# Layer 0's output kept in PSUM as layer 1's first copy, low parts on GpSimd, layer 2's sums on VectorE

## The edit

- From the fourth step (s >= 3) ScalarE writes the hidden rows of layer 0 back into `Z0` in PSUM, both halves, after it has read the direct rows; VectorE's products of tiles 0 to 7 of layer 1 read them there. `hs[0:64, ..., 0]` is still written, as the source of the second copy, which now takes three DMAs.
- The low parts of cut tiles below 8 in these steps are made by GpSimd.
- Layer 2 is passed through relu in one ScalarE instruction a step, and summed by one VectorE instruction a step.
- The lists of tiles change: which are cut (9 of 16 in these steps, 8 before; 6 in the third step), single tiles instead of pairs, and tiles 0 to 7 all ahead of the next step's layer 0 from the fourth step on.
- The ring of plain tiles has eight places instead of four. Loads of fields 4 to 7 move one step earlier, several offsets in the list change, and the warm-up multiplies 12 times 256 columns of another tile instead of 3 times 512, from an earlier load on.

```diff
-L0_UNITS = ((0, 2, PLAIN), (FOLD, 1, CUT), (3, 2, PLAIN))
+L0_SHORT = ((0, 2, PLAIN), (FOLD, 1, CUT), (3, 2, PLAIN))
+L0_UNITS = ((0, 1, PLAIN), (1, 1, PLAIN), (FOLD, 1, CUT), (3, 1, PLAIN), (4, 1, PLAIN))
...
+L1_THIRD = ((0, 1, PLAIN), (1, 1, PLAIN), (2, 1, CUT), (3, 1, PLAIN), (8, 1, PLAIN), (9, 1, CUT), (10, 1, CUT),
+            (11, 1, PLAIN),
+            (4, 1, CUT), (12, 1, PLAIN), (5, 1, PLAIN), (13, 1, PLAIN), (6, 1, PLAIN), (14, 1, CUT),
+            (7, 1, PLAIN), (15, 1, CUT))
-L1_UNITS = ((0, 1, PLAIN), (1, 1, CUT), (2, 1, PLAIN), (3, 1, CUT),
-            (8, 1, PLAIN), (9, 1, CUT), (10, 2, PLAIN),
-            (4, 1, CUT), (5, 1, CUT), (6, 1, PLAIN), (7, 1, CUT),
-            (12, 2, PLAIN), (14, 1, CUT), (15, 1, CUT))
+L1_UNITS = ((0, 1, CUT), (1, 1, PLAIN), (2, 1, CUT), (3, 1, PLAIN), (4, 1, CUT), (5, 1, PLAIN), (6, 1, PLAIN),
+            (7, 1, PLAIN),
+            (14, 1, CUT), (15, 1, CUT), (12, 1, PLAIN), (13, 1, PLAIN),
+            (8, 1, CUT), (9, 1, CUT), (10, 1, CUT), (11, 1, CUT))
...
-WARM_UP = 3
+WARM_UP = 12
...
-    RING, NRAW, NGATH = [4, 4], 3, 4
-    BY_ACT = 3
+    RING, NRAW, NGATH = [8, 4], 3, 4
+    BY_ACT = R.index(ROWS) + 1
+    CUTS = [q for q in range(len(SEQ)) if KIND[q] == CUT]
+    OF_POOL = [SEQ[q][0] == 1 and SEQ[q][1] >= BY_ACT and SEQ[q][2] < NX for q in CUTS]
...
-    ACT_Z0, ACT_Z1, ACT_R, ACT_SUM = 3, 3, 6, 6
+    ACT_Z0, ACT_DIRECT = 3, [2, 2, 4]
+    ACT_Z1 = [3, 5] + [4] * (STEPS - 2)
+    ACT_SUM = [6, 6] + [5] * (STEPS - 2)
+    ACT_R = [7, 10] + [13] * (STEPS - 2)
...
-                pool.wait_ge(h_ready, 2 * (s + 1))
+                pool.wait_ge(h_source, s - BY_ACT + 1)
                 w = WIDE[s]
-                for to, first, n in ((0, TURN, P - TURN), (P - TURN, 0, TURN)):
+                for to, first, n in ((TURN, 0, H), (0, TURN, TURN), (P - TURN, 0, TURN)):
...
+            def low_parts(s):
+                for nth, q in enumerate(CUTS):
+                    if SEQ[q][1] == s and OF_POOL[nth]:
+                        pool.wait_ge(high_done, nth + 1)
+                        place, w = nth % RING[CUT], WIDE[s]
+                        nc.gpsimd.tensor_tensor(low[:, place, 0:w], raw[:, nth % NRAW, 0:w],
+                                                high[:, place, 0:w].bitcast(f32), ALU.subtract)\
+                            .then_inc(low_done[1], 1)
...
+            def hidden_upper(s):
+                w = WIDE[s]
+                act.wait_ge(direct_ready, s - BY_ACT + 1)
+                nc.scalar.activation(Z0[H:O, 0:w], Z0[0:H, 0:w], ACT.Relu, bias=bias_sb[0:H, B_0:B_0 + 1])
+            def hidden_source(s):
+                w = WIDE[s]
+                wait_product(act, END[1][s - 2])
+                nc.scalar.activation(hs[0:H, s % 2, 0, 0:w], Z0[0:H, 0:w], ACT.Relu,
+                                     bias=bias_sb[0:H, B_0:B_0 + 1]).then_inc(h_source, 1)
+            def hidden_lower(s):
+                w = WIDE[s]
+                nc.scalar.activation(Z0[0:H, 0:w], Z0[0:H, 0:w], ACT.Relu, bias=bias_sb[0:H, B_0:B_0 + 1])\
+                    .then_inc(v1_ready, 1)
...
-            def finish_layer2(s, g):
-
+            def finish_layer2(s):
                 act.wait_ge(s_done, s + 1)
-                at = FIRST[s] // J
-                nc.scalar.activation(r2[32:32 + J, g * D:(g + 1) * D], S[0:J, g * D:(g + 1) * D], ACT.Relu,
-                                     bias=bias_sb[0:J, B_2:B_2 + 1], accum_out=rs[32:32 + J, at + g:at + g + 1])\
-                    .then_inc(rs_ready, 1)
+                if s:
+                    act.wait_ge(rs_ready, s)
+                qw = WIDE[s] // J
+                nc.scalar.activation(r2[32:32 + J, 0:qw], S[0:J, 0:qw], ACT.Relu,
                                      bias=bias_sb[0:J, B_2:B_2 + 1]).then_inc(r_ready, 1)
...
-                if layer and t == 0:
+                if layer and t == 0 and s >= BY_ACT:
+                    dve.wait_ge(v1_ready, s - BY_ACT + 1)
+                elif layer and t == 0:
                     dve.wait_ge(h_ready, 2 * (s + 1))
...
+                other = y[:, slot, 0:w] if not layer else Z0[:, 0:w] if s >= BY_ACT and t == 0 else hs[:, slot, t, 0:w]
...
+            def sum_layer2(s):
+                dve.wait_ge(r_ready, s + 1)
+                at = FIRST[s] // J
+                nc.vector.tensor_reduce(rs[32:32 + J, at:at + GROUPS[s]],
+                                        r2[32:32 + J, 0:WIDE[s] // J].rearrange("p (b d) -> p b d", d=D),
                                         AX.X, ALU.add).then_inc(rs_ready, 1)
...
-                    nc.tensor.matmul(S[:, :], wf_b[:, 0, :], w0_b[:, :, :].rearrange("p t o -> p (t o)"),
+                    nc.tensor.matmul(S[:, 0:2 * P], ring_sb[:, 0:P], ring_sb[:, 0:2 * P],
                                      start=True, stop=True)
...
-            pe.wait_ge(w0_in, 16 * 4)
+            pe.wait_ge(ring_in, 16)
             keep_warm(WARM_UP)
```

More of the change, by code:

```diff
@@ L68, in units_of @@
     if layer:
-        units = L1_FIRST if s == 0 else L1_SHORT if rows[s] < ROWS else L1_UNITS
+        units = L1_FIRST if s == 0 else L1_SHORT if rows[s] < ROWS else L1_THIRD if rows[s - 1] < ROWS else L1_UNITS
     else:
-        units = L0_UNITS if s else L0_FIRST
+        units = L0_FIRST if s == 0 else L0_SHORT if rows[s] < ROWS else L0_UNITS
     return [(layer, s, *unit) for unit in units]
@@ L257, in build @@
         high_done = sem("high_done")
-        low_done = sem("low_done")
+        low_done = [sem("low_of_dve_done"), sem("low_of_pool_done")]
         used = [sem("plain_used"), sem("cut_used")]
@@ L267, in build @@
         z0_free = sem("z0_free")
+        direct_ready = sem("direct_ready")
+        h_source = sem("h_source")
+        v1_ready = sem("v1_ready")
         z1h_ready = sem("z1h_ready")
@@ L300, in wait_used, with low_count, wait_low @@
             engine.wait_ge(used[KIND[q]], NTH[q] + 1)
+        def low_count(nth):
+            return low_done[OF_POOL[nth]], OF_POOL[:nth].count(OF_POOL[nth]) + 1
+        def wait_low(engine, nth):
+            engine.wait_ge(*low_count(nth))
         def loads(s):
@@ L376, in load_x_pair @@
                     if i < NEAR:
-                        wait_product(sp, last_with(s - 2, NX + (NEAR - 1 if R[s - 2] < R[s] else i + 1)))
+                        over = range(NX, NX + NEAR) if R[s - 2] < R[s] else (NX + i, NX + i + 1)
+                        wait_product(sp, max(last_with(s - 2, tile) for tile in over))
                     else:
@@ L382, in load_x_pair @@
                         elif i > NEAR:
-                            for tile in (NX + NEAR + 1, NX + NX - 1):
-                                wait_product(sp, last_with(s - 1, tile))
+                            wait_product(sp, max(last_with(s - 1, NX + tile) for tile in range(NEAR, NX)))
                 w = WIDE[s]
@@ L412, in _ @@
                     load_far(1)
-                if s >= 2:
-                    load_far(s)
+                if s == 2:
+                    load_far(2)
+                if 2 <= s < STEPS - 1:
+                    load_far(s + 1)
                 if s == 3:
@@ L436, in turn_h, with gather @@
             def turn_h(s):
-                pool.wait_ge(h_ready, 2 * (s + 1))
+                pool.wait_ge(h_source, s - BY_ACT + 1)
                 w = WIDE[s]
-                for to, first, n in ((0, TURN, P - TURN), (P - TURN, 0, TURN)):
+                for to, first, n in ((TURN, 0, H), (0, TURN, TURN), (P - TURN, 0, TURN)):
                     pool.dma_start(hs[to:to + n, s % 2, 1, 0:w], hs[first:first + n, s % 2, 0, 0:w])\
                         .then_inc(h_in[s % 2], 16)
-            for s in range(STEPS):
-                slot = s % NGATH
[L446 to L451, removed]
+            def low_parts(s):
[6 more added lines that the diff above has]
+                            .then_inc(low_done[1], 1)
+            def gather(s):
+                slot = s % NGATH
                 if s >= NGATH:
@@ L461, in _ @@
                         .then_inc(gathered_first if at < PACE else gathered[slot], 16)
-            for s in (STEPS - 2, STEPS - 1):
+            gather(0)
+            gather(1)
+            pool.wait_ge(x_selected, 2)
+            gather(2)
+            pool.wait_ge(h_ready, 4)
+            gather(3)
+            gather(4)
+            for s in range(BY_ACT, STEPS):
                 turn_h(s)
+                low_parts(s)
+                if s + 2 < STEPS:
+                    gather(s + 2)
         @block.scalar
@@ L515, in direct_layer0, with wait_direct0 @@
                 w = WIDE[s]
-                if s >= 2:
+                if s >= BY_ACT:
+                    wait_used(act, END[0][s])
                     act.wait_ge(summed, sum(CHUNKS[:s - 1]))
                 nc.scalar.activation(direct[H:O, s % 2, 0:w], Z0[H:O, 0:w], ACT.Relu,
-                                     bias=bias_sb[H:O, B_0:B_0 + 1]).then_inc(z0_free, 1)
```

(82 more changed lines are left out.)

33 lines of the change are left out of this document (12 added, 21 removed).

## What the kernel has to compute

```python
def _cin(x, Ws, bs):                       # x: (B, 32 fields, 32)
    h, directs = x, []
    for i, (W, b) in enumerate(zip(Ws, bs)):         # outputs O = 128, 128, 1
        O, H = W.shape[0], h.shape[1]
        z = jnp.einsum('bhd,bmd,ohm->bod', h, x, W.reshape(O, H, F))
        z = jax.nn.relu(z + b[None, :, None])
        if i < n_layers - 1:
            h, direct = z[:, :O // 2, :], z[:, O // 2:, :]
        else:
            direct = z
        directs.append(direct)
    return jnp.sum(jnp.concatenate(directs, axis=1), axis=-1)

e = jnp.stack([tbl_f[ids[:, f]] for f in range(32)], axis=1)   # 32 table lookups
z = _cin(e, (W0, W1, W2), (b0, b1, b2))
h = jnp.concatenate([z, dense_ctx], axis=1)
h = jnp.maximum(h @ W_top1 + b_top1, 0.0)
h = jnp.maximum(h @ W_top2 + b_top2, 0.0)
y = h @ W_top3
```

## Baseline

| what | value |
|---|---|
| median of 3 runs (lowest, highest) | 320.15 us (318.38, 320.25) |
| profiled execution: time, span of the slowest core | 320.33 us, 318.5 us |
| spans of the 8 cores | 310.2 to 318.5 us |
| TensorE (PE) busy | 300.7 us (94%), 982 matmuls |
| VectorE (DVE) busy | 277.5 us (87%), 254 instructions |
| ScalarE (ACT) busy | 210.0 us (66%), 717 instructions |
| GpSimd (POOL) busy | 89.1 us (28%), 81 instructions |

### Its profile

The page is one execution under the profiler, slowest core; times in us unless marked ns, Lnnn a source line. Parts: engine busy times, 40 slices in busy tenths (PEclk is TensorE's granted clock), DMA queues, the critical chain, the costliest instruction groups (busy, mean ns, idle before and its releaser), DMA issues.

```text
span 318.5 us, 3498 instructions; the slowest of 8 cores (310.2 to 318.5 us)
## 1 busy us (share of the span) xinstructions
PE 300.7 (94%) x982; PEld 172.8 (54%) x982; DVE 277.5 (87%) x254; ACT 210.0 (66%) x717; POOL 89.1 (28%) x81
## 2 busy tenths in 40 slices
PE   0969999997999999999999999999999999989997
PEld 0644555543555655555556554565556555555476
DVE  2337998956999999999999899999999999989961
ACT  1036176676828569956995599757995599549942
POOL 4654048860004830183008600582010001000000
PEclk9969999997999999999999999999999999999999
DMA  6339492189386947493658448572857000920000
GB/s 128 106 71 254 153 308 103 56 242 327 153 310 222 269 108 231 191 270 104 182 216 217 129 119 325 119 224 56 316 189 223 0 1 0 264 67 0 1 0 2
DMA packets 16646, 49.81 MB, mean 156 GB/s; under 512 B 2977, under 2 KB 8370, under 8 KB 12914
## 3 DMA queue, kind: packets, MB, share of 16 engines
q1 hardware_dynamic: 12898, 44.45, 43.1%
q0 software_dynamic: 3008, 4.20, 6.2%
q10 hardware_dynamic: 720, 0.93, 1.3%
HBM read 43.48 MB, written 2.95 MB: 146 GB/s over the span
## 4 chain that ended last, share of the span: by engine, by line
PE 41%; DVE 23%; issue 13%; DMA 11%; ACT 9%; ACTq 1%; POOL 0%; DVEq 0%
PE Z_even L849 20%; DMA hs<-hs 9%; PE Z L849 9%; DVE raw L699 8%; DVE plain L699 7%; DVE low L708 6%; ACT hs L501 2%; PE Z_odd L849 2%; ACT direct L542 2%; PE Z_odd L954 2%; ACT high L492 2%; PE GS L941 1%; DMA wf_b<-wfb 1%; PE Z_even L892 1%; PE GS L954 1%
## 5 line engine op out<-in xcount | busy, mean ns | idle before, releaser
L492 ACT ACTIVATE high<-raw 128x1024 fp32r<-128x1024 f32 (+2 forms) x68 | 67.9, 1004 | 67.4 <-DVE raw L699 58.4
L458 POOL DMA_INDIRECT gath<-table,rows_sb x64 | 81.9, 1279 | 36.7 <-issue 16.5
L708 DVE TENSOR_TENSOR low<-raw,high 128x1024 fp32r<-128x1024 f32 x60 | 73.4, 1223 | 7.3 <-ACT high L492 7.1
L849 PE MATMUL Z_even<-plain,w_sb 128*128 128x512 f32 x152 | 71.4, 604 | 0.5 <-issue 0.5
L849 PE MATMUL Z<-plain,w_sb 128*128 128x512 f32 x128 | 60.2, 612 | 2.9 <-DVE plain L699 2.9
L699 DVE TENSOR_TENSOR plain<-xs,hs 128x1024 f32<-128x1024 f32 (+2 forms) x38 | 51.3, 1360 | 6.5 <-ACT hs L501 3.8
L849 PE MATMUL Z_odd<-plain,w_sb 128*128 128x512 f32 x120 | 55.1, 592 | 0.0
L542 ACT ACTIVATE direct<-direct 128x32 f32<-128x32 f32 x224 | 48.3, 217 | 0.7
L441 POOL DMA_DIRECT2D hs<-hs x12 | 6.5, 543 | 141.6 <-ACT hs L501 141.6
L699 DVE TENSOR_TENSOR raw<-xh,hs 128x1024 f32<-128x1024 f32 x37 | 44.5, 1221 | 0.0
L849 PEld LDWEIGHTS Z_even<-plain,w_sb 128*128 128x128 f32 x152 | 28.9, 192 | 27.4 <-issue 24.9
(11 more groups left out here) (90 smaller groups left out, 289.0 us busy)
## 6 DMA issues: line engine op xcount, KB each, us to landing
xs<-fields_scratch SPq DMA_DIRECT2D x14, 1024.0 KB, 10.1
xh<-fields_scratch SPq DMA_DIRECT2D x14, 1024.0 KB, 7.8
y<-fields_scratch SPq DMA_DIRECT2D x7, 512.0 KB, 6.0
xf<-fields_scratch SPq DMA_DIRECT2D x7, 512.0 KB, 9.1
fields_scratch<-gath SPq DMA_DIRECT2D x21, 128.0 KB, 2.0
hs<-hs POOLq DMA_DIRECT2D x6, 384.0 KB
gath<-table,rows_sb POOLq DMA_INDIRECT x64
w_sb<-w SPq DMA_DIRECT2D x1, 1024.0 KB
```

Source lines behind the costliest of these rows:

```text
L458: nc.gpsimd.indirect_dma_start(gath[:, slot, g * D:(g + 1) * D], None, table, bass.IndirectOffsetOnAxis(rows_sb[:, at:at + 1], 0))\
L492: nc.scalar.activation(to, src, ACT.Copy).then_inc(high_done, 1)
L708: nc.vector.tensor_tensor(low[:, place, 0:w], raw[:, of, 0:w], high[:, place, 0:w].bitcast(f32), ALU.subtract).then_inc(low_done, 1)
L849: last = nc.tensor.matmul(Z[:, cols], weights, features[:, cols], start=(at + k == 0), stop=end and k == len(passes) - 1)
```

## Measured

Change in run time: +4.0%.

| | before | after |
|---|---|---|
| median (lowest, highest) of 4 runs | 319.26 us (317.7, 320.25) | 331.49 us (328.36, 334.3) |
| ratio after / before | | 1.040, 95% interval 1.033 to 1.046 |
| profiled execution: span of the slowest core | 318.5 us | 330.1 us |
| spans of the 8 cores, their mean | 310.2 to 318.5, 313.3 us | 316.2 to 330.1, 321.7 us |
| VectorE busy | 277.5 us (87%) | 270.6 us (82%) |

The kernel became slower by 4%. The predicted 315.5 us, and the whole range of 311 to 321 us, are missed.

What follows compares the result with a forecast made beforehand. The prediction took TensorE to set the pace: 1.3 us less work on it plus 1.5 and 1.8 us won back from waits make 4.6 us, so 315.5 us, range 311 to 321 us.

Steps and rivals of the forecast that it cites:

- TensorE sets the pace ... so VectorE's saving pays only where TensorE waits: From 230 to 270 us TensorE is busy all 40.00 us, VectorE 39.63; VectorE's saving counts only in TensorE's waits.
- the 10 that the prediction's terms add up to: VectorE's work: 17 us less for low parts, about 3 us more for layer 2's sums, 4 us for split pairs.
- A cut tile 0.33 us cheaper, 4 more of them, 1.3 us: Layer 1 on TensorE: a cut tile takes 1.39 us, not 1.72; 60 cut against 56 gives 1.3 us less.
- The copy of hidden rows by DMA has ample time: Tiles 8 to 15 come after layer 0, so the copy is no longer needed within two tiles.
- 1.5 us back at 72 to 80 us: Stretch where TensorE is busy 5.98 of 8.00 us at mean clock 0.79: about 1.5 us won back.
- 1.8 us back near the end: From 270 to 305 us, VectorE being the limit: 1.8 us of TensorE's 1.85 us idle won back.
- The new warm-up counted as zero: Start of the kernel: the new warm-up gains nothing, since the low clock lies after it.
- The way to slower: GpSimd's 18 low parts make TensorE wait some 1.8 us in each of six steps: 326 us; slower by over 1%: 0.14.

Runs made afterwards that it cites:

- both edits: Kernel after, with the store of step s + 2's fields ahead of the loads of fields 4 to 7 and ScalarE's Z0 reads one place later: 320.82 us.

## Review

### Why the prediction was wrong

The prediction was that the kernel would go from 320.15 to 315.5 us: TensorE sets the pace and gets 4 tiles' worth of cheaper work (1.3 us), and two waits of TensorE that the trace showed shrink (1.5 and 1.8 us). Measured was 331.5 us against 319.3, a ratio of 1.040.

The main cause of the 12 us is that the loads of fields 0 to 3 land too late in the steps from the fourth on. Two parts of the change bear on this. The first is the order of SyncE's queue, and it is shown. The loads of fields 4 to 7, moved one step earlier, now wait there for products of the current step, and the store of the next fields and the loads behind it wait with them; the store then lands in 5.2 to 7.6 us (medians of the cores) instead of 1.8 to 2.0. With that store alone put ahead, the kernel took 322.3 us and the ratio fell from 1.040 to 1.016. The second is the order of tiles. Tiles 0 to 7 must now all precede the next layer 0, since they read their factor from the PSUM tile that it overwrites; so tiles 8 to 11, whose products free the places of fields 0 to 3, come last in a step. By the lists, eight tiles lie between the product that frees the last of these places and the next layer 0, where before there were 22; VectorE starts such products 1.14 us apart, so eight are some 9 us. This holds for the blocks after the fourth; the loads of the fourth go by the list of an earlier step, in which tiles 8 to 11 don't come last. And indeed the store alone brought the distance from block 3 to 4 down to 34.4 us on every core, while the next two stayed at 35.8 and 36.6 us. With the store ahead and ScalarE's order mended, the ratio was 1.013; with the loads of fields 0 to 3 cut to 32 columns as well, it was 0.994. Late transfers thus hold most of the 4%: 2.4 points are the order of the queue, and up to 1.9 points the loads of fields 0 to 3 that are still late after that. That the order of tiles is what keeps those late is argued from the lists, not tested; they also take longer to land than before, close behind the loads of fields 4 to 7 (medians of 11.7 to 15.6 us with both edits, 6.2 to 10.4 before).

A second cause is ScalarE's order: two instructions of 1.1 us, which wait for layer 0's last matmul, stand ahead of the high part that the first of five cut tiles in a row needs. With ScalarE's reads of that PSUM tile one place later in its list the distance of the last steps went from 35.2 to 34.1 us, against 33.8 to 33.9 before; in the time of the whole kernel this was lost within the interval (1.036 against 1.040), because the late loads took it back.

Point by point:

- "TensorE sets the pace ... so VectorE's saving pays only where TensorE waits": right of the kernel before. The saving in VectorE's work came, though 7 us of it (277.5 to 270.6 us busy) and not the 10 that the prediction's terms add up to; between the last two layer-0 blocks VectorE's work only fell from 33.4 to 32.7 us (means of the cores), so it stays close behind TensorE's 34.1. That TensorE goes on without waits is the step that failed when it was carried over: the sum took TensorE to be fed in the new kernel as in the old, and put down no term for new waits. The full 40.00 of 40.00 us that TensorE was busy from 230 to 270 us was a property of the old order with its slack, in which the places of fields 0 to 3 came free in mid-step. In a whole step of the new kernel TensorE was busy 34.15 of 35.20 us by the profile, where the old step took 33.80.
- A cut tile 0.33 us cheaper, 4 more of them, 1.3 us: the price held, 1.39 and 1.72 us in the new trace. But that price is TensorE's alone. A cut tile also needs a high part and a low part, and five in a row ask 2.3 us each of VectorE where TensorE takes 1.4.
- The copy of hidden rows by DMA has ample time, as tiles 8 to 15 come after layer 0: right, VectorE has no wait for it among its largest. The prediction thus had in hand that tiles 8 to 11 move to the end, and did not ask which transfer waits for them.
- 1.5 us back at 72 to 80 us: more came. The distance between layer-0 blocks there fell from 31.1 to 26.1 us, of which 1.4 us is a moved cut tile, so about 3.6 us. No run isolated which edit gave it.
- 1.8 us back near the end, of the 1.85 that TensorE was idle from 270 to 305 us on the slowest core: nothing came. From the last layer-0 block to the end took 55.6 us before and 56.6 us after, with 0.7 us more of TensorE's work in it, so 0.3 us was lost. The wait was also oversized: its gaps of 1.29 and 0.57 us do end with VectorE's instructions, but VectorE, named as the limit there, was busy only 31.99 of the 35.00 us, and on six of the eight cores TensorE was idle only 0.6 us in this stretch. With ScalarE's reads one place later the time to the end is 55.5 us.
- The new warm-up counted as zero: the first layer-0 block comes at a mean of 35.8 us, before at 35.4, while single cores lie between 32.8 and 43.3 us; that is no difference that these traces can carry.
- The way to slower was seen in GpSimd's low parts, with 326 us. Slower came, by another way: with those parts back on VectorE the kernel took 332.5 us, no less. With the store ahead and ScalarE's order mended, GpSimd's parts gain 2.6 us (320.8 against 323.4 us). What of that rival was true is small: a part takes 2.38 us and not 5, and GpSimd does hold VectorE back, about 1 us in each of the late steps, as the last section shows.

What stays open: what part of 1.3% the kernel with both edits would still lose if only the places of fields 0 to 3 came free earlier, with full loads; no order of tiles was tried for that. Even with short loads a late step takes 34.1 us against 33.8 before, though TensorE's work in it is 0.3 us less by the prices; no run shows what holds it. The slowest core lost more (11.6 us) than the mean (8.4 us). The late loads vary from core to core (37.1 to 41.2 us and 36.3 to 38.1 us for the same distances). And 3.5 of the 11.6 us lie ahead of the first layer-0 block (43.3 us, against 39.8 on the slowest core before): TensorE, VectorE and ScalarE stood still for over 5 us at about 20 us, and the granted clock was then low for 10 us. No run here shows what they stood for.

### What to carry to other kernels

A share of 100% on the pacing engine belongs to the order of the work as much as to the engine. When a change reorders tiles, list for each buffer which tile now frees it, when its next load can be issued, what stands ahead of that load in its queue, and how many tiles are left until its first use; here loads that take 8.2 to 9.4 us to land (medians of four cores, kernel after) had eight tiles, some 9 us of products, between the product that frees their place and the block that needs them. Then do the same for each in-order engine: an instruction that waits for the pacing engine must not stand ahead of one that feeds it.

### What was not expected of the hardware

In these traces a VectorE product with both inputs in SBUF is held back by a GpSimd `tensor_tensor`, and one with an input in PSUM is not. Kernel after:

```profile
222.26 1.22 DVE L765 TENSOR_TENSOR raw<-xh,Z 128x1024 f32<-128x1024 f32 x1
222.39 2.39 POOL L470 TENSOR_TENSOR low<-raw,high 128x1024 fp32r<-128x1024 f32 x1 [1.00 <-ACT high L527]
223.40 3.48 DVE L765 TENSOR_TENSOR plain<-xh,Z 128x1024 f32<-128x1024 f32 x3
```

```profile
225.89 2.35 POOL L470 TENSOR_TENSOR low<-raw,high 128x1024 fp32r<-128x1024 f32 x1 [1.10 <-ACT high L527]
...
227.12 2.20 DVE L765 TENSOR_TENSOR plain<-xs,y 128x1024 f32<-128x1024 f32 x1
```

The products from `xh` and `Z` (PSUM) take 1.22 us each beside GpSimd, or 3.48 us for three. The product of `xs` and `y` (both SBUF) that starts under GpSimd's third low part takes 2.20 us, against 1.21 us for the next one: it ends 1.1 us after GpSimd's end at 228.24 us, as if it had begun only then. It happens on all eight cores ahead of each of the last two layer-0 blocks (2.18 to 2.21 us) and on four of them ahead of the sixth; ahead of blocks 4 and 5, where the product waits for its load, it doesn't. With the low parts on VectorE the same group takes 1.22 us on average. GpSimd's own 2.38 us are not lengthened. The Trainium skill, "SBUF — State Buffer", section "SBUF: two separate sides", tells of an exclusive lock on a port pair that a VectorE operation with two SBUF inputs and a GpSimd operation that reads SBUF take for the whole instruction; this trace agrees, with the 2.20 us above. The trace also shows what keeping the first copy in PSUM does: the products of tiles 0 to 7, which run beside the GpSimd parts, take their usual 1.22 us.
